# Scan of a Mamba-2 block: gate made as channel tiles four slots ahead, z transposes left out, operands of two scan products exchanged

### What does this kernel compute?

```python
proj = hidden_states @ in_proj_w.T                 # gate 8192, hBC 8192 + 2*8*128, dt 128
gate, hBC, dt = ...
hBC = silu(causal_conv1d_k4(hBC)); x, B, C = ...   # 128 heads of 64, 8 groups, state 128
dt = softplus(dt + dt_bias); A_dt = -exp(A_log) * dt
# chunks of 128 tokens
M      = (C @ B^T) * exp(segment_sum(A_dt))        # per head, 128 x 128
Y_diag = M @ (x * dt)
states = B^T @ (x * dt * decay_states); carried over the chunks with decay_chunk
Y_off  = (C @ states) * exp(cumsum(A_dt))
y = Y_diag + Y_off + D * x
y = y * rsqrt(mean(y**2) + eps) * norm_w * silu(gate)
return y @ out_proj_w.T
```

### Which lines change?

Everything in the scan gets channels on the partitions and tokens along the row. The gate of a half step is made as 4 channel tiles x 2 halves of 512 tokens, one of these 8 parts in each slot, four slots ahead of use, with the weights as the stationary operand; its tanh and silu go with it, into a buffer of their own (sgate). Y_diag and Y_off exchange their operands, so that y and z come out with channels on the partitions and the four transposes of z in each slot are left out. Y_diag becomes 8 matmuls of 128 tokens instead of 16 of 64, Y_off becomes 4 of 128 columns instead of 1 of 512. The decay of Y_off now lies along the row: it is loaded for each chunk by two broadcasting DMAs. The sum of squares now runs over partitions: ScalarE squares, GpSimd adds the four channel tiles into a running sum (three adds), and TensorE totals it at the end by a product with ones. The skip product reads the channel tiles. B and C have buffers of their own, and the copy of both once a group falls away. Operands in the gate's product change sides; the count of its matmuls stays 12 a slot.

```diff
@@ sync
+            def load_row_decay(hs, c):
+                for j in range(2):
+                    src = exp_d[c, hs * HH:(hs + 1) * HH, :].rearrange("(a j) l -> j a l", j=2)[j, :, :]
+                    sp.dma_start(by_tile(row_decay[64 * j:64 * j + 64, :]), src.partition_broadcast(64)
+                                 ).then_inc(sem["decay_in"], 16)
+                        if c < NCH - 1:
+                            if 7 * hs + c > 0:
+                                sp.wait_ge(sem["yoff_e"], 7 * hs + c)
+                            load_row_decay(hs, c + 1)
@@ gpsimd
+            def square_sum(m, c, first_hs):
+                pool.wait_ge(sem["ysq"], m + 1)
+                pool.tensor_tensor(y[:, 0:256], y[:, 0:256], y[:, 256:512], ALU.add).then_inc(sem["sq_half"], 1)
+                pool.wait_ge(sem["sq_half"], m + 1)
+                if first_hs:
+                    pool.tensor_tensor(ssq[:, c, :], y[:, 0:128], y[:, 128:256], ALU.add).then_inc(sem["ssq"], 1)
+                    return
+                pool.tensor_tensor(y[:, 0:128], y[:, 0:128], y[:, 128:256], ALU.add).then_inc(sem["sq_tile"], 1)
+                pool.wait_ge(sem["sq_tile"], m - NCH + 1)
+                pool.tensor_tensor(ssq[:, c, :], ssq[:, c, :], y[:, 0:128], ALU.add).then_inc(sem["ssq"], 1)
...
-                        pool.tensor_tensor(heads(xskip[:, :]), heads(xtok[:, :]), per_head(dskip[half][:, :]),
+                        pool.tensor_tensor(by_tile(xskip[:, :]), xch[half][:, :, chunk_cols(c)],
+                                           dskip[:, hs, :].unsqueeze(2).to_broadcast([128, XT, CHUNK]),
                                            ALU.mult).then_inc(sem["xskip"], 1)
+                        if not start:
+                            square_sum(n - 1, (c - 1) % NCH, n <= NCH)
                         more = not (last and half)
                         if c < NCH - 1 or more:
                             mask(n + 1, (c + 1) % 2, 8 * g + (8 * half + c + 1) // 2 + 1)
@@ scalar
             def z_high(m):
-                act.wait_ge(sem["ztr"], m + 1)
-                act.activation(zt_h[:, :, :].rearrange("p a n -> p (a n)"), p_tr, ACT.Copy).then_inc(sem["zh"], 1)
+                act.wait_ge(sem["z"], m + 1)
+                act.activation(zt_h[:, :, :], by_tile(z[:, :]), ACT.Copy).then_inc(sem["zh"], 1)
             def square(m):
-                act.activation(y[:, :], y[:, :], ACT.Square, accum_out=ssq[:, bass.ds(m, 1)]).then_inc(sem["ysq"], 1)
+                act.activation(y[:, :], y[:, :], ACT.Square).then_inc(sem["ysq"], 1)
                         if not start:
+                            if not (first and half == 0 and c == 1):
+                                act.wait_ge(sem["outp"], n - 1)
+                            z_high(n - 1)
                             square(n - 1)
...
-                        act.wait_ge(sem["gate_ready"], n + 1)
-                        if not start:
-                            act.wait_ge(sem["ztr"], n)
-                        act.activation(zg[:, :], p_gate, ACT.Tanh, scale=0.5).then_inc(sem["gate_tanh"], 1)
+                        if n + XT < PARTS:
+                            gate_tanh(n + XT)
@@ vector
                                           gb[:, c, 0, :].unsqueeze(1).to_broadcast([128, HH, CHUNK]), ALU.mult
                                           ).then_inc(sem["mmat"], 1)
+                        if not start:
+                            gated(n - 1, (c - 1) % NCH)      # z = y * sgate, was the end of the slot before
+                            z_low(n - 1)
...
-                            dve.tensor_copy(bc[:, :, :].rearrange("p a n -> p (a n)"),
-                                            bc_next[:, :, :].rearrange("p a n -> p (a n)")).then_inc(sem["bc_copied"], 1)
...
-                            dve.wait_ge(sem["ysq"], n)
-                            dve.tensor_tensor(heads(y[:, :]), heads(p_yoff), per_head(tabs[half][:, 1, c, :]),
-                                              ALU.mult).then_inc(sem["yoff_e"], 1)
+                            dve.wait_ge(sem["decay_in"], 32 * (7 * hs + c))
+                            dve.wait_ge(sem["ssq"], n)
+                            dve.tensor_tensor(y[:, :], p_yoff, row_decay[:, :], ALU.mult).then_inc(sem["yoff_e"], 1)
@@ tensor
+                        def gate_part(p):
+                            hs_p, _, i = part_of(p)
+                            pe.wait_ge(sem["gate_l"], XT * hs_p + i + 1)
...
+                                if p > XT:
+                                    pe.wait_ge(sem["gate_silu"], p)
+                            product(p_part(p), [((gate_wh[:, i, k, :], gate_wl[:, i, k, :]),
+                                                 (xt_h[:, k, part_tokens(p)], xt_l[:, k, part_tokens(p)]))
+                                                for k in range(KT)]).then_inc(sem["gate_ready"], 1)
                         def yoff():
-                            pe.matmul(p_yoff, bc[:, 1, sl], state[:, :], start=True, stop=True).then_inc(sem["yoff"], 1)
+                            for i in range(XT):
+                                ic = slice(i * 128, (i + 1) * 128)
+                                mm = pe.matmul(p_yoff[:, ic], state[:, ic], c_ch[g % 2][:, sl], start=True, stop=True)
+                            mm.then_inc(sem["yoff"], 1)
...
                             if start:
+                                gate_part(0)
+                                gate_part(1)
                                 to_tokens(0, 0, 0, 0)
+                                gate_part(2)
+                                gate_part(3)
...
-                        gate_begin()
-                        if not start:
-                            pe.wait_ge(sem["xtok"], n + 1)
-                            z_transpose(n - 1)
-                        gate_end()
+                        if n + XT < PARTS:
+                            gate_part(n + XT)
...
                         for h in range(HH):
                             hc = slice(h * HEAD_P, (h + 1) * HEAD_P)
-                            for rows in COL_TILES:
-                                mm = pe.matmul(p_ydiag[rows, hc], abc[c % 2][:, h, rows], xdt[:, hc], start=True, stop=True)
+                            ic = slice(h // 2 * CHUNK, (h // 2 + 1) * CHUNK)
+                            mm = pe.matmul(p_ydiag[COL_TILES[h % 2], ic], xdt[:, hc], abc[c % 2][:, h, :], start=True, stop=True)
```

More of the change, by code:

```diff
@@ L146, in mamba @@
         xch = [xch0, t("xch1", [128, XT, TOK])]
-        bc = t("bc", [128, 2, TOK])
-        bc_next = t("bc_next", [128, 2, TOK])
+        b_ch = t("b_ch", [128, TOK])
+        c_ch = [t(f"c_ch{i}", [128, TOK]) for i in range(2)]
         raw = t("raw", [128, KT * HC + XT])
-        gate_wh = [t(f"gate_wh{i}", [128, KT, HC], F32R) for i in range(2)]
-        gate_wl = [t(f"gate_wl{i}", [128, KT, HC], F32R) for i in range(2)]
+        gate_wh = t("gate_wh", [128, XT, KT, 128], F32R)
+        gate_wl = t("gate_wl", [128, XT, KT, 128], F32R)
+        sgate = t("sgate", [128, XT, TOK])
         out_wh = t("out_wh", [128, XT, DIM], F32R)
@@ L154, in mamba @@
         cw = t("cw", [128, CONV_TILES, 5])
-        tabs = [t(f"tabs{i}", [128, 5, NCH, HH]) for i in range(2)]
-        dskip = [t(f"dskip{i}", [128, HH]) for i in range(2)]
+        tabs = [t(f"tabs{i}", [128, 4, NCH, HH]) for i in range(2)]
+        dskip = t("dskip", [128, HSTEPS, XT])
+        row_decay = t("row_decay", [128, HC])
         abc = [t(f"abc{i}", [128, HH, CHUNK]) for i in range(2)]
@@ L199, in pre_prod @@
             return prod if u % 2 else prod_b
-        tap_terms = [[xch[1][:, i, :] for i in range(3)], [bc[:, 0, :], bc[:, 1, :],
+        tap_terms = [[xch[1][:, i, :] for i in range(3)], [b_ch[:, :], c_ch[0][:, :],
                                                                acc[:, 6:8, :].rearrange("p b n -> p (b n)")]]
@@ L224, in unit_tile, with unit_dst @@
                 return (hs + 1) * XT + i
-            return HSTEPS * XT + GROUPS * half + g + 1
-        def unit_dst(half, i):
-            return xch[1 - half][:, i, :] if i < XT else bc_next[:, half, :]
+            return HSTEPS * XT + GROUPS * (1 - half) + g + 1
+        def unit_dst(g, half, i):
+            if i < XT:
+                return xch[1 - half][:, i, :]
+            return b_ch[:, :] if half else c_ch[(g + 1) % 2][:, :]
         def units(half, last):
@@ L233, in mamba @@
         PRE_TILES = [DT_TILE, 0, 1, 2, 3, HSTEPS * XT, HSTEPS * XT + GROUPS]
-        PRE_DST = [None] + [xch[0][:, i, :] for i in range(XT)] + [bc[:, 0, :], bc[:, 1, :]]
+        PRE_DST = [None] + [xch[0][:, i, :] for i in range(XT)] + [b_ch[:, :], c_ch[0][:, :]]
         def unit_raw_of(no):
@@ L256, in norm_half, with part_of, part_tokens, p_part @@
             return (g + 1, 0) if half == 2 else (g, half)
+        def part_of(p):
+            return p // NCH, (p % NCH) // XT, p % XT
+        def part_tokens(p):
```

(155 more changed lines are left out.)

148 lines of the change are left out of this document (81 added, 67 removed).

### What does the profiler show before the change?

The page is one execution under the profiler, slowest core; times in us unless marked ns, Lnnn a source line. Parts: engine busy times, 40 slices in busy tenths (PEclk is TensorE's granted clock), DMA queues, the critical chain, the costliest instruction groups (busy, mean ns, idle before and its releaser), DMA issues. The chain is left out here.

```text
span 1891.8 us, 31348 instructions
## 1 busy us (share of the span) xinstructions
PE 1831.7 (97%) x11604; PEld 1419.5 (75%) x11604; DVE 1420.3 (75%) x1717; ACT 1010.7 (53%) x2231; POOL 1221.3 (65%) x970
## 2 busy tenths in 40 slices
PE   6899999999999999999999999999999999998996
PEld 5677777777777777777777777777777777677885
DVE  6677786777776876778677777687677868795778
ACT  5555555565555555555556555555555555553431
POOL 3776667577676667666757667666766676773433
PEclk9999999999999999999999999999999999999998
DMA  3422212222212221221222221222122122302211
GB/s 106 150 69 79 88 62 88 78 73 84 82 46 87 79 88 67 79 88 62 88 78 73 83 82 46 88 79 87 68 79 87 62 88 68 112 23 62 78 34 45
DMA packets 55367, 145.00 MB, mean 77 GB/s; under 512 B 11696, under 2 KB 17072, under 8 KB 51120
## 3 DMA queue, kind: packets, MB, share of 16 engines
q1 hardware_dynamic: 55216, 143.00, 22.9%
HBM read 137.57 MB, written 5.24 MB: 75 GB/s over the span
## 5 line engine op out<-in xcount | busy, mean ns | idle before, releaser
L747 DVE SCALAR_TENSOR_TENSOR xch<-psum,cw,xch 128x1023 f32<-128x1023 f32 x186 | 237.3, 1276 | 193.3 <-ACT xch L552 193.1
L574 ACT ACTIVATE abc<-abc,tabs 128x128 f32<-128x128 f32 x1024 | 312.8, 388 | 41.4 <-POOL abc L440 40.9
L983 PE MATMUL psum<-xt_h,unit_wh 128*128 128x512 f32 (+1 forms) x664 | 261.3, 394 | 2.7 <-DVE xt_l L274 1.4
L983 PE MATMUL psum<-xt_l,unit_wh 128*128 128x512 f32 (+1 forms) x664 | 259.7, 391 | 0.0
L983 PE MATMUL psum<-xt_h,unit_wl 128*128 128x512 f32 (+1 forms) x664 | 259.4, 391 | 0.0
L490 POOL TENSOR_TENSOR xdec<-xtok,tabs 128x512 f32<-128x512 f32 x112 | 140.1, 1251 | 157.0 <-ACT xtok L579 155.3
L494 POOL TENSOR_TENSOR xdt<-xtok,tabs 128x512 f32<-128x512 f32 x128 | 183.0, 1429 | 72.4 <-ACT xtok L579 72.4
L983 PE MATMUL psum<-gate_wh,xt_h 128*128 128x512 f32 x512 | 227.2, 444 | 0.6 <-ACT gb L582 0.6
L983 PE MATMUL psum<-out_wh,zt_h 128*128 128x512 f32 x512 | 213.2, 416 | 0.0
L983 PE MATMUL psum<-out_wl,zt_h 128*128 128x512 f32 x512 | 202.6, 396 | 0.0
L983 PE MATMUL psum<-gate_wl,xt_h 128*128 128x512 f32 x512 | 202.5, 396 | 0.0
(11 more groups left out here) (174 smaller groups left out, 4142.6 us busy)
## 6 DMA issues: line engine op xcount, KB each, us to landing
abc<-acs_scratch SPq DMA_DIRECT2D x128, 512.0 KB, 3.7
unit_raw<-w_unit SPq DMA_DIRECT2D x79, 256.0 KB, 2.6
raw<-w_out SPq DMA_DIRECT2D x16, 1026.0 KB, 6.4
raw<-w_gate SPq DMA_DIRECT2D x16, 1024.0 KB, 4.8
f_raw<-w_unit SPq DMA_DIRECT2D x20, 256.0 KB, 2.7
down_raw<-w_down SPq DMA_DIRECT2D x11, 256.0 KB, 2.9
acc<-x SPq DMA_DIRECT2D x2, 1024.0 KB, 6.8
tables_scratch<-xch SPq DMA_DIRECT2D x1, 2048.0 KB, 9.5
```

Source lines behind the costliest of these rows:

```text
L574: last = act.activation(abc[c % 2][:, h, :], abc[c % 2][:, h, :], ACT.Exp, bias=tabs[half][:, 0, c, h:h + 1])
L747: dve.scalar_tensor_tensor(dst[:, j:TOK], prod[:, 0:TOK - j], w[:, 3 - j:4 - j], dst[:, j:TOK], ALU.mult, ALU.add).then_inc(sem["tap"], 1)
L983: mm = pe.matmul(dst, a, b, start=(first and i == 0), stop=(last and i == n - 1))
```

### How fast was the old version?

| | |
|---|---|
| median of 3 runs | 1893.67 us (1892.68 to 1895.07) |
| the profiled execution, its own time | 1893.49 us |
| its span in the trace | 1891.8 us |
| granted TensorE clock, mean | 0.991 of full |
| TensorE matmul busy | 1831.7 us, 97% |
| TensorE weight loads busy | 1419.5 us, 75% |
| VectorE busy | 1420.3 us, 75% |
| ScalarE busy | 1010.7 us, 53% |
| GpSimd busy | 1221.3 us, 65% |
| DMA | 145.00 MB, mean 77 GB/s |

### What was predicted before the run?

TensorE was taken to bound the scan: some 80 us less on it, about 32 back through GpSimd's adds (20) and the last half step (12), giving 1846 us, range 1806 to 1884.

### What happened to the run time?

Run time went up by 7.4%.

| | before | after |
|---|---|---|
| median | 1893.18 us (1890.26 to 1895.07, 4 runs) | 2034.27 us (2029.67 to 2036.15, 4 runs) |
| ratio to before, 95% interval | | 1.0743 (1.072 to 1.0767) |
| span of the profiled execution | 1891.8 us | 2033.6 us |
| granted TensorE clock, mean | 0.991 | 0.981 |

The account below looks back on a forecast made before the run.

Parts of the forecast that it names:

- TensorE bounds the scan: Whole scan: TensorE is busy 97% without gaps, so work taken from it shortens the run until another chain catches up.
- TensorE's term, some 80 us: TensorE alone: 56 us from z transposes, 26 from Y_diag, less 6 for Y_off, plus most of the prelude's wait.
- The z transposes: TensorE, each slot: four transposes and the later start of the next matmul go, 0.44 us a slot, 56 over 128.
- Y_diag: TensorE, each slot: same columns in half as many matmuls and weight loads, 1.08 to 0.88 us, 26 us less.
- The 4 us counted for the prelude: Ahead of the scan: early gate parts fill most of TensorE's 4.6 us wait in the prelude.
- The adds, 20 us in one slot of each half step: GpSimd, chunk 1: 1.7 us of adds delay the state's decay; Y_off of chunk 2 waits 1 to 1.5 us.
- The wait that was priced: TensorE, Y_off of chunk 2: waits about 1 to 1.5 us for the state, 20 us over 16 half steps.
- The gating and z's low part moved on VectorE: VectorE: z_low and the gating from SBUF beside a busier GpSimd, off the path, cost little; no size given.
- The last half step, about 12 us lost: Last half step, without units: the ring through Y_diag's operand, z, its square and GpSimd's adds sets the pace, 12 us lost.
- The rival: Every slot: the new ring through GpSimd, some 9.5 us, grows with contention and sets the pace, about 1920 us; slower given 0.13.

### Why was the prediction wrong?

The prediction was 1846 us (1806 to 1884); the time was 2034.27 us, from 1893.18. The main cause of the loss is two delays in the chains through the other engines, of about equal weight, which make TensorE wait for operands that were ready ahead of time before. The three adds of the sum of squares on GpSimd cost 98.5 us: with them alone left out the changed kernel takes 1935.78 us. Making z at the head of VectorE's slot instead of at its end costs 85.7 us: with z alone put back it takes 1948.57 us. With both undone it takes 1856.93 us, 36 us under the kernel before.

- **That TensorE bounds the scan, and work taken from it shortens the run until another chain catches up.** True of the kernel before, but the reserve was not measured. In the mean of 14 half steps, a unit's low weights were ready 2.1 us before TensorE used them in slots 0, 3 and 6, and the state 1.24 us before Y_off in slots 2, 5 and 7. After the change these are 0.05 to 0.34 us and 0.06 to 0.29 us. The ring from a copy of x over GpSimd's operands and mask and ScalarE's decays to the next copy has grown with them: in a slot without a unit from 8.49 us, where the slot takes 9.59, to 11.19 us, where it takes 11.46. But the ring does not set a slot by itself: with z put back and the adds in place it takes 10.63 us from the x of slot 5 to that of slot 6, and slot 5 still takes TensorE's 9.12 us.
- **TensorE's term, some 80 us.** The z transposes were sized right: gate with transposes 3.21 us before, 2.80 after. Y_diag was mis-sized, 1.08 to 1.02 us where 0.88 was estimated; half as many matmuls and weight loads for the same columns brought 0.06 us, not 0.20. The 4 us counted for the prelude did not come: the scan's first copy of the state starts at 94.2 us, where it started at 92.5. Measured in a slot that doesn't wait, the term is 0.43 to 0.44 us, about 56 us over 128 slots; 36 us of it reach the time with both chains undone, where slot 2 still takes 9.89 us.
- **The adds, 20 us in one slot of each half step.** This is the step that failed. The 1.7 us of their own time was right; the three adds stand at 0.73, 0.46 and 0.46 us. The wait that was priced came too: with the adds in place and z put back, TensorE waits 21.9 us for the state, in 16 waits. What was wrong was to charge the adds only there and in the last half step. They stand ahead of the mask in every slot, and what GpSimd makes behind them comes later as well: TensorE then waits another 28.1 us for the units' low weights, in 40 waits, in slots 0, 3 and 6. Slots 5 and 7, with 9.12 and 9.11 us, are hardly held. Put alone on the kernel before, the adds cost 48.8 us. In the changed kernel they cost 98.5 us, and with z put back still 91.6 us (1948.57 against 1856.93), so that the square, made later there, explains little of it: 48.8 us and the 36 us that the change saves without them add up to 85, for what TensorE saves is lost behind the adds too.
- **The gating and z's low part moved on VectorE, "which off the path costs little".** This failed as well; it cost 85.7 us. z became the first link of the slot's chain: it waits behind Y_diag's operand, and ScalarE, which rounds z to its high part, stands at z for 402 us in all. That sum is no measure of the cost, since without the adds it is 448 us in a run 98.5 us shorter. The cost lies mostly in the short slots: without the adds, slots 5 and 7 take 10.43 and 10.67 us with z at the head and 9.12 and 8.43 us with z at the end. In slot 3 a unit's first tap starts 1.5 us after its product without the adds and 0.2 us with z put back as well, in the mean, and the slot takes 14.60 us in both. Putting the taps back ahead of z gained 22.2 of 78.9 us; the rest was not isolated. One timeline shows z's own 1.53 us and the wait for its high part ahead of the gate's silu, and TensorE's wait for that silu is 21.7 us without the adds and 2.5 us with z put back as well.
- **The last half step, about 12 us lost.** It lost 22 us (100.8 to 123.3 us), on the mechanism that was named, z with its square and the adds: 14.5 us of it go with the adds left out, 9.1 us with z put back. TensorE's mean granted clock is 0.85 of full in this stretch, where it was 0.95 (at the lower of its two levels, 1.2 GHz, for 37 us, where it was 10); TensorE waits more there, busy 87.5 of 123.3 us for 89.3 of 100.8. How much of the 22 us the clock costs wasn't isolated.
- **The rival, a ring from mask over decays, z, its square and GpSimd's adds to the next mask in every slot, at 1920 us.** Right in kind, and too small: its sum was some 9.5 us, and from mask to mask in a slot without a unit it took 11.49 us (988.75 to 1000.24), other work of ScalarE and VectorE on the way included; the adds wait for the square there (0.42 us). By the sum of 9.5 us it stood 0.5 us above TensorE's short slot after the change, 9.59 less 0.6 us, which is 24 us in 48 short slots: enough to narrow the forecast, not to reverse it.

Open: whether the adds cost by their place ahead of the mask or by their load on GpSimd at any place wasn't tried, nor a kernel that keeps the sum of squares on another engine.

### What carries over to other kernels?

Where one engine is at 97%, the others have reserve only by the average. Measure for each operand that the busy engine takes how long it is ready before its use (here 2.1 us for the units' weights and 1.24 us for the state), and compare that with what the change puts ahead of it (1.65 us of adds) and takes from the busy engine's slot (0.44 us). Once the reserve is gone, whatever stands ahead of that operand costs time in every such slot, and an operation moved from the end of one slot to the head of the next can do the same. On an engine that runs its program in order, a wait at one instruction holds all behind it, related or not: ScalarE's 3.81 us at z held a tap whose product was ready.

### What did the runs show of the hardware?

VectorE's product of two SBUF operands took 0.69 us in the median at the end of the slot and 1.53 us at its head, same shape and operands; in the slot shown GpSimd was at work beside it, and its xskip took 1.48 us, where one slot earlier it took 1.04 us. In the runs without the adds, moving z back did not save the time: z fell from 1.54 to 0.85 us in the mean and the next two-operand product, z's low part, rose from 0.76 to 1.32 us. The Trainium skill, page "SBUF — State Buffer", section "SBUF: two separate sides", says that a VectorE operation with two SBUF inputs and a GpSimd operation that reads SBUF exclude one another for the whole instruction. This trace fits it, with 0.69 against 1.53 us: from 993.19 to 998.06 us GpSimd's three products and VectorE's two, 3.1 and 1.9 us where undisturbed, take 4.9 us together. No run separates it from both going slower at once.

Y_diag with 64 columns of weights took 64 ns a matmul record of 128 columns (1.02 us for 16), and 34 ns a record of 64 columns before (1.08 us for 32). A record of 128 columns with full-width weights (128 columns of them) took 111 ns in Y_off (0.89 us for 8). So records that write the two halves of the partitions in turn follow one another at a little over half the distance of full-width ones, in both forms nearly the same per column. That the two halves overlap would explain it; no run tells that from a half-width record being shorter by itself.
